# A four-block transformer on one core: the second block's expert weights in half-matrices of four experts, its slots' chain reordered, two query products moved

**Profiler page.** How to read it: one execution, slowest core, us unless ns; L and a number is a source line. 1 busy time by engine, 2 the same in 40 slices (tenths; PEclk the granted TensorE clock), 3 DMA queues, 4 the chain that set the end, 5 groups by cost and what they waited for, 6 DMA issues and landing times.

```text
span 2390.1 us, 42495 instructions
## 1 busy us (share of the span) xinstructions
PE 2263.4 (95%) x16306; PEld 1325.7 (55%) x16306; DVE 1639.2 (69%) x4249; ACT 1253.6 (52%) x2822; POOL 733.7 (31%) x730
## 2 busy tenths in 40 slices
PE   8999999998997999989899999999999999999998
PEld 3333333334633867766566666666666656665665
DVE  6788888885501845668776677667766776777654
ACT  4666666664221522247666656665565565565540
POOL 3343332220111411144433333333323333333311
PEclk7999999999999999999999999999999999999999
DMA  7444433324197020000000000000001000000001
GB/s 239 154 143 129 118 114 117 120 83 162 78 390 314 2 89 19 28 29 11 6 5 6 5 2 6 6 3 30 14 6 52 8 12 23 19 5 23 22 21 39
DMA packets 72073, 158.44 MB, mean 66 GB/s; under 512 B 6640, under 2 KB 49504, under 8 KB 64320
## 3 DMA queue, kind: packets, MB, share of 16 engines
q1 hardware_dynamic: 69312, 146.55, 17.5%
q0 software_dynamic: 2560, 9.18, 1.7%
HBM read 116.39 MB, written 35.13 MB: 63 GB/s over the span
## 4 chain that ended last, share of the span: by engine, by line
PE 70%; DVE 16%; DMA 5%; ACT 4%; issue 3%; POOL 2%; SPq 0%; POOLq 0%; DVEq 0%; ACTq 0%
PE banks L2022 9%; PE banks L2000 7%; PE banks L1881 6%; PE banks L1895 5%; PE banks L232 4%; PE banks L272 4%; PE banks L245 4%; PE banks L1925 3%; PE banks L1982 3%; PE banks L1940 2%; DVE arena L2556 2%; DVE arena L481 2%; DMA arena<-in_e_Wg 2%; PE banks L1907 2%; PE banks L298 2%
## 5 line engine op out<-in xcount | busy, mean ns | idle before, releaser
L481 DVE TENSOR_REDUCE arena<-banks 128x1 f32<-128x512 f32 x512 | 323.5, 682 | 69.3 <-PE banks L232 69.2
L393 ACT ACTIVATE arena<-banks 128x512 f32<-128x512 f32 x512 | 279.9, 595 | 142.5 <-PE banks L245 140.3
L2022 PE MATMUL banks<-arena 128*128 128x512 f32 x640 | 295.0, 597 | 5.9 <-DVE arena L2260 5.9
L2104 ACT ACTIVATE arena<-arena 128x256 f32<-128x256 f32 (+1 forms) x512 | 286.3, 562 | 6.6 <-DVE arena L2213 6.2
L2352 POOL TENSOR_TENSOR arena<-arena 128x512 f32<-128x512 f32 x128 | 162.9, 1273 | 410.2 <-DVE arena L2244 410.2
L1881 PE MATMUL banks<-arena 128*128 128x512 f32 x512 | 241.5, 594 | 2.8 <-DVE arena L2244 2.8
L232 PE MATMUL banks<-arena 96*128 96x512 bf16 x512 | 203.6, 401 | 14.0 <-DVE arena L481 12.3
L245 PE MATMUL banks<-arena 128*128 128x512 bf16 x512 | 193.9, 384 | 2.9 <-ACT arena L393 2.2
L2022 PEld LDWEIGHTS banks<-arena 128*128 128x128 f32 x640 | 117.0, 191 | 132.1 <-issue 120.2
L2348 POOL TENSOR_TENSOR arena<-arena 128x16 f32<-128x16 f32 x64 | 187.6, 2931 | 5.3
L2076 ACT ACTIVATE arena<-arena 128x256 f32<-128x256 f32 (+1 forms) x256 | 102.1, 471 | 152.6 <-DVE arena L2189 152.6
(11 more groups left out here) (302 smaller groups left out, 4352.1 us busy)
## 6 DMA issues: line engine op xcount, KB each, us to landing
arena<-in_e_W SPq DMA_DIRECT2D x32, 1024.0 KB, 13.1
arena<-stacks SPq DMA_DIRECT2D x64, 384.0 KB, 4.6
arena<-in_e_Wg SPq DMA_DIRECT2D x16, 1024.0 KB, 14.9
stacks<-arena SPq DMA_DIRECT2D x32, 384.0 KB, 2.5
stacks<-arena SPq DMA_DIRECT2D x32, 256.0 KB, 2.8
arena<-dens POOLq DMA_DIRECT2D x32, 256.0 KB, 4.7
arena<-in_xT SPq DMA_DIRECT2D x8, 512.0 KB, 7.5
stacks<-arena SPq DMA_DIRECT2D x32, 128.0 KB, 2.7
```

The source lines that it names most:

```text
L393: e.activation(ex[:, j], self.psum[:, self.exp_bank1(k)], ACT.Exp).then_inc(s["a_e"], 1)
L481: e.tensor_reduce(split(self.maxima[n % 2][:, 0:16], TILES, UNIT)[:, t, j:j + 1], self.psum[:, k % 3], AX.X, ALU.max, negate=True).then_in ...
L2022: i = e.matmul(bank, weights[:, c], self.hT[:, c], start=c == 0, stop=c == 1)
L2104: k = e.activation(pr[:, h, at:], pr[:, h, at:], ACT.Exp, bias=mx[:, h:h + 1], scale=rn[:, h:h + 1], accum_out=den[:, h:h + 1])
```

**Old kernel.**

| what | value |
|---|---|
| measured time, median | 2394.83 us |
| the profiled execution's own time | 2391.94 us |
| its span in the profile | 2390.1 us |
| TensorE busy / VectorE busy | 2263.4 us (95%) / 1639.2 us (69%) |
| granted TensorE clock, whole span | 0.984 |
| slots' chain from the end of the head products to the first expert product | 643.6 to 654.4 us |
| expert stage | 654.4 to 764 us |
| first scores of the tokens | from 769.47 us |
| ScalarE's table load ahead of the first exp (line L1082) | at 773.63 us, 1.28 us |
| first exp, first scaled product of the softmax finished by GpSimd | 774.92 us, 779.94 us |

**Task.**

```python
def _mha(q, k, v, Wq, bq, Wk, bk, Wv, bv, Wo, bo):      # 16 heads of 16
    qh, kh, vh = (q @ Wq + bq), (k @ Wk + bk), (v @ Wv + bv)   # each split in heads
    attn = softmax(einsum('bqhd,bkhd->bhqk', qh, kh) / sqrt(16))
    return einsum('bhqk,bkhd->bqhd', attn, vh).reshape(Bq, Lq, 256) @ Wo + bo

q = broadcast_to(slot_query, (Bx, 16, 256))
o = q + _mha(q, x, x, d_Wq, d_bq, d_Wk, d_bk, d_Wv, d_bv, d_Wo, d_bo)
os = o.reshape(Bx, 16, 1, 256)
h = _layernorm(os, e_ln_g, e_ln_b)
u = silu(einsum('besd,edf->besf', h, e_W1) + e_b1)      # e_W1: 16 x 256 x 1024
g = silu(einsum('besd,edf->besf', h, e_Wg) + e_bg)      # e_Wg: 16 x 256 x 1024
y = einsum('besf,efd->besd', u * g, e_W2) + e_b2        # e_W2: 16 x 1024 x 256
o = o + y.reshape(Bx, 16, 256)
out = _mha(x, o, o, c_Wq, c_bq, c_Wk, c_bk, c_Wv, c_bv, c_Wo, c_bo)
```

**Change tried.** The expert weights are laid out in DRAM as 24 pieces of 2 MB, each with one half of one kind of matrix of four experts: hidden columns for `e_W1` and `e_Wg`, hidden rows for `e_W2`. The ring has five places of 2 MB (as large in all), three of them loaded early, and each place is released after its own half's products. The product u*g, its transposes and the down projection go by halves too. In the slots' chain, query unit 0 is cut in two around the output product `h_mm` 2, three units instead of four are made there, and GpSimd's eight additions of the bias `c_bo` wait for the transposed, normalised slots. The expert bias `e_b2` is added before the experts instead of behind them. The keys' product, its eviction and the block form `kblk` come ahead of the values' eviction, in banks 6 and 7. An exp of one column is put ahead of the pipeline, and the last two query units (14 and 15, those of the last sequence) move from the experts into the first two slots, behind `c_vo`.

```diff
-RING2, EARLY2 = 10, 6
-ORDER2 = [(m, 4 * q + j) for q in range(4) for m in ("e_W1", "e_Wg", "e_W2") for j in range(4)]
+
+RING2, EARLY2, PLACE2 = 5, 3, 4096
+ORDER2 = [(m, 2 * q + n) for q in range(4) for m in ("e_W1", "e_Wg", "e_W2") for n in range(2)]
...
-FIRST_QUERIES = 4
+FIRST_QUERIES, EXPERT_QUERIES = 3, 14
...
+    def tensor2_query_half(self, e, w, unit, c):
+        b, f = QUERIES[unit]
+        if c == 0:
             w.wait_ge("l_cw", 64)
             w.wait_ge("q_x", unit)
-            for c in range(CHUNKS):
-                i = e.matmul(self.psum[:, 7], self.W2["c_Wq"][:, c, f * P:(f + 1) * P], self.xT[:, b, c, 1:], start=c == 0, stop=c == 1)
-            i.then_inc(self.s["q_mm"], 1)
+        return e.matmul(self.psum[:, 7], self.W2["c_Wq"][:, c, f * P:(f + 1) * P], self.xT[:, b, c, 1:], start=c == 0, stop=c == 1)
...
-        self.tensor2_queries(e, w, (0,))
+
+        self.tensor2_query_half(e, w, 0, 0)
         w.wait_ge("h_v", 1)
         for g in range(4):
             i = e.matmul(ps[:, 0, 0:256], self.headsT[:, g], self.wo_d[g // 2][:, g % 2], start=g == 0, stop=g == 3)
         i.then_inc(s["h_mm"], 1)
-        self.tensor2_queries(e, w, (1, 2))
+        self.tensor2_query_half(e, w, 0, 1).then_inc(s["q_mm"], 1)
+        self.tensor2_queries(e, w, (1,))
...
-        self.tensor2_queries(e, w, (3,))
+        self.tensor2_queries(e, w, (2,))
...
+                    weight = self.landed2(w, 6 * q + bank)
                     for k in range(CHUNKS):
                         for j in range(4):
-                            o = 12 * q + 4 * which + j
-                            w.wait_ge("l_e%d" % (o % RING2), 16 * (o // RING2 + 1))
-                            e.matmul(ps[32 * j:32 * j + 32, bank], hT[:, k, 4 * q + j], split(self.ring2[o % RING2], CHUNKS, HIDDEN)[:, k, n * 512:(n + 1) * 512],
-                                     start=k == 0, stop=False, skip_group_check=True)
+                            e.matmul(ps[32 * j:32 * j + 32, bank], hT[:, k, 4 * q + j], split(weight[:, j], CHUNKS, 512)[:, k], start=k == 0, stop=False, skip_group_check=True)
...
-            w.wait_ge("x_mul", q + 1)
             for n in range(2):
+                w.wait_ge("x_mul", 2 * q + n + 1)
...
-            w.wait_ge("x_hidT", 2 * q + 2)
             if q:
                 w.wait_ge("x_out", q)
-            for f in range(8):
-                for j in range(4):
-                    o = 12 * q + 8 + j
-                    w.wait_ge("l_e%d" % (o % RING2), 16 * (o // RING2 + 1))
-                    i = e.matmul(ps[32 * j:32 * j + 32, 6, 0:256], hidT[:, f, 32 * j:32 * j + 32], split(self.ring2[o % RING2], 8, 256)[:, f],
-                                 start=f == 0, stop=f == 7, skip_group_check=True)
-            i.then_inc(s["x_down"], 1)
+            for n in range(2):
+                w.wait_ge("x_hidT", 2 * q + n + 1)
+                weight = self.landed2(w, 6 * q + 4 + n)
+                for f in range(4):
+                    for j in range(4):
+                        i = e.matmul(ps[32 * j:32 * j + 32, 6, 0:256], hidT[:, 4 * n + f, 32 * j:32 * j + 32], split(weight[:, j], 4, 256)[:, f],
+                                     start=n + f == 0, stop=n * f == 3, skip_group_check=True)
+                i.then_inc(s["x_down"], 1)
...
-        w.wait_ge("x_out", 5)
+        w.wait_ge("x_out", 4)
+        w.wait_ge("q_x", EXPERT_QUERIES)
         for n, name in enumerate(("c_Wk", "c_Wv")):
             for f in range(CHUNKS):
                 for c in range(CHUNKS):
-                    i = e.matmul(ps[:, n, f * P:(f + 1) * P], W[name][:, c, f * P:(f + 1) * P], self.oT[:, c], start=c == 0, stop=c == 1)
+                    i = e.matmul(ps[:, 6 + n, f * P:(f + 1) * P], W[name][:, c, f * P:(f + 1) * P], self.oT[:, c], start=c == 0, stop=c == 1)
             i.then_inc(s["k_mm"], 1)
-        w.wait_ge("k_kv", 2)
...
-                w.wait_ge("q_x", 2 * SEQS)
+                w.wait_ge("q_x", 2 * a + 2)
...
+                if a < 2:
+                    w.wait_ge("k_kv", 2)
+                    self.tensor2_queries(e, w, (EXPERT_QUERIES + a,))
             if 0 <= c < SEQS:
                 w.wait_ge("c_aT", 2 * c + 2)
                 w.wait_ge("c_cp", c + 1)
                 for pair in range(2):
                     if c:
                         w.wait_ge("c_x", 2 * (c - 1) + pair + 1)
+                    else:
+                        w.wait_ge("q_x", len(QUERIES))
...
+    def landed2(self, w, o):
+        w.wait_ge("l_e%d" % (o % RING2), 16 * (o // RING2 + 1))
+        return split(self.ring2[o % RING2], 4, PLACE2 // 4)
...
+        e.activation(self.st2[:, 10:11], self.ident[:, 0:1], ACT.Exp)
...
+                if a < 2:
+                    self.scalar2_queries(e, w, (EXPERT_QUERIES + a,))
...
-        e.tensor_copy(self.oT, split(ps[:, 5, 0:256], CHUNKS, P)).then_inc(s["h_v"], 1)
+
+        for c in range(CHUNKS):
+            bias = repeated(split(S("e_b2T"), CHUNKS, SLOTS2)[:, c], SEQS)
+            i = e.tensor_tensor(split(self.oT[:, c], SEQS, SLOTS2), split(ps[:, 5, c * P:(c + 1) * P], SEQS, SLOTS2), bias, ALU.add)
+        i.then_inc(s["h_v"], 1)
         w.wait_ge("h_v", 4)
         for q in range(4):
-            w.wait_ge("x_act", 4 * q + 4)
-            e.tensor_tensor(self.u2, self.u2, self.g2, ALU.mult).then_inc(s["x_mul"], 1)
-            w.wait_ge("x_down", 2 * q + 1)
+            for n in range(2):
+                half = slice(n * 512, (n + 1) * 512)
+                w.wait_ge("x_act", 4 * q + 3 + n)
+                e.tensor_tensor(self.u2[:, half], self.u2[:, half], self.g2[:, half], ALU.mult).then_inc(s["x_mul"], 1)
+            w.wait_ge("x_down", 3 * q + 2)
...
-        w.wait_ge("x_out", 4)
-        for c in range(CHUNKS):
-            out = split(self.oT[:, c], SEQS, SLOTS2)
-            i = e.tensor_tensor(out, out, repeated(split(S("e_b2T"), CHUNKS, SLOTS2)[:, c], SEQS), ALU.add)
-        i.then_inc(s["x_out"], 1)
-        for n, (bias, scale) in enumerate((("c_bk", 0.25), ("c_bv", 1.0))):
-            w.wait_ge("k_mm", n + 1)
-            for f in range(CHUNKS):
-                i = e.tensor_scalar(self.kvT[:, n, f], ps[:, n, f * P:(f + 1) * P], S(bias)[:, f:f + 1], scale, ALU.add, ALU.mult)
-            i.then_inc(s["k_kv"], 1)
-        w.wait_ge("k_kv", 2)
+        w.wait_ge("k_mm", 1)
+        self.vector2_kv(e, 0, "c_bk", 0.25)
+        w.wait_ge("k_kv", 1)
         for f in range(CHUNKS):
             kb = split(self.kvT[:, 0, f], SEQS, SLOTS2).unsqueeze(2).to_broadcast([P, SEQS, 2, SLOTS2])
             i = e.tensor_tensor(split(self.kblk[:, f].rearrange("p b c -> p (b c)"), SEQS, 2, SLOTS2), kb, spread(repeated(S("pair_of"), SEQS), [P, SEQS, 2, SLOTS2]), ALU.mult)
         i.then_inc(s["c_kb"], 1)
+        w.wait_ge("k_mm", 2)
+        self.vector2_kv(e, 1, "c_bv", 1.0)
...
+        w.wait_ge("h_hT", 1)
...
-            q, which = o // 12, o % 12 // 4
-            if which < 2:
-                w.wait_ge("x_up", 4 * q + 2 * which + 2)
+            q, half = o // 6, o % 6
+            if half < 4:
+                w.wait_ge("x_up", 4 * q + half + 1)
             else:
-                w.wait_ge("x_down", 2 * q + 1)
+                w.wait_ge("x_down", 3 * q + half - 3)
...
-    for n in ("e_W1", "e_Wg", "e_W2"):
-        big[n] = np.stack([_chunked(w) for w in D[n]])
+
+    for n in ("e_W1", "e_Wg"):
+        big[n] = np.stack([_chunked(w) for w in D[n]]).reshape(4, 4, 128, 2, 2, 512).transpose(0, 4, 2, 1, 3, 5).reshape(8, 128, 4096)
+    big["e_W2"] = np.stack([_chunked(w) for w in D["e_W2"]]).reshape(4, 4, 128, 2, 1024).transpose(0, 3, 2, 1, 4).reshape(8, 128, 4096)
```

More of the change, by code:

```diff
@@ L163, in layout1 @@
         self.maxima = [r.take(32) for _ in range(2)]
-        assert r.at >= self.R + 11296 + 2048 * EARLY2
+        assert r.at >= self.R + 11296 + PLACE2 * EARLY2
         self.w1proj = split(r.take(512), 2, CH)
@@ L805, in layout2 @@
         self.hid2 = Columns(self.arena, wide, wide + HIDDEN).take(HIDDEN)
-        r = Columns(self.arena, self.ring2_at, self.ring2_at + RING2 * 2048)
-        self.ring2 = [r.take(2048) for _ in range(RING2)]
+        r = Columns(self.arena, self.ring2_at, self.ring2_at + RING2 * PLACE2)
+        self.ring2 = [r.take(PLACE2) for _ in range(RING2)]
         r = Columns(self.arena, self.R + 22336, r.at)
@@ L860, in tensor2_queries @@
         for unit in units:
-            b, f = QUERIES[unit]
+            self.tensor2_query_half(e, w, unit, 0)
+            self.tensor2_query_half(e, w, unit, 1).then_inc(self.s["q_mm"], 1)
+    def tensor2_query_half(self, e, w, unit, c):
+        b, f = QUERIES[unit]
+        if c == 0:
             w.wait_ge("l_cw", 64)
             w.wait_ge("q_x", unit)
-            for c in range(CHUNKS):
-                i = e.matmul(self.psum[:, 7], self.W2["c_Wq"][:, c, f * P:(f + 1) * P], self.xT[:, b, c, 1:], start=c == 0, stop=c == 1)
-            i.then_inc(self.s["q_mm"], 1)
```

(28 more changed lines are left out.)

**After the run.** The edit hardly moved the run time (-0.47%).

The changed kernel takes 2384.23 us (median of 8 runs, 2380.17 to 2393.15), the kernel before 2395.88 us (8 runs, 2393.54 to 2400.45): 11.65 us less, a ratio of 0.9953 with a 95% interval of 0.994 to 0.9966. The two profiled executions differ by only 7.7 us in span (2390.1 and 2382.4), because the first block, whose code is the same, happened to take 3.3 us longer in the one after. So all stages are compared here from one event, in one profiled execution of each kernel: the start of the slots' value product (64 small matmuls, at 641.67 us before and at 644.97 us after).

What follows compares the result with a forecast made beforehand. The expert stage was taken as bound by weight loads, the rest by TensorE. Gains of 4.9 (restart), 2.3 (tail), 2.1 (bias, values) and 0.9 (table load) less 3 (query units) gave 7.2 us: 2387.5 us, range 2383.5 to 2391.5.

Steps and rivals of the forecast that it cites:

- the experts are bound by the loads, and that an earlier refill moves everything: Expert stage: weight loads stand still until the first place is released; an earlier restart should shift everything behind it.
- The forecast of 4.9 us earlier: First refill of the expert ring: 2.9 us from release by halves, 2.0 us from a shorter chain to the products.
- GpSimd's bias additions held VectorE up: Chain ahead of the experts: VectorE's 2.21 us instruction ran beside GpSimd's additions, which now wait; part of 2.0 us.
- loads and rate stay as they are: Expert weight loads: the remaining 38 MB keep their rate, 419 GB/s before the change.
- the tail behind the last weights gets 2.3 us shorter: Down projection: only half stays behind the last landing, 1.8 us at full clock, 3.7 at half; gain 1.4 to 3.3.
- the expert bias and the values leave the chain, 2.1 us: Behind the experts: bias addition (0.5 us) and the values' product and eviction (about 1.6 us) leave the chain.
- the two query units cost 3 us in the first slots: First slots: units of 1.9 us each nearly fit at full clock, lose up to 7 us at 1.2 GHz; 3 taken.
- The table load, 0.9 us: First softmax: the table load saves 0.9 us ahead of the first exp.
- The forecast's strongest way to a slower kernel: Last experts to second slot: TensorE's clock falls, pieces +7 us, queries 7 us, about 2398 us; chance of slower 0.03.
- the rest passes the gain on one to one: Behind the first slots: the TensorE-bound rest passes on the whole 7.2 us gain.

**Why the time fell by more than predicted.**

**Main cause.** In the expert stage 38 MB of weights come in after the first products, at 421 to 428 GB/s with all 16 DMA engines busy, and nothing moves before the first place of the ring is released. The change issues the first refill 4.5 us earlier, counted from the start of the slots' value product, ahead of the experts (14.05 us instead of 18.6), and the last weights land 6.0 us earlier. Behind them u*g, its transposes and the down projection now go by halves, and the down projection starts 2.5 us before the last landing instead of 0.4 us before it. With everything by halves put back alone, the kernel took 2393.01 us (the kernel before, measured beside it, 2396.94), which is 7.2 us over the changed kernel by the ratios, and the next block began 7.3 us later; the whole change is worth 11.5 us there. This is the one part whose share shows in the measured times. The other shares below are distances in one profiled execution of each kernel: with the old order ahead of the experts, the coarser release, the units put back or rows of 8 KB, the ratios to the kernel before (0.9931 to 0.9961) cannot be told from the changed kernel's 0.9953.

The forecast was a gain of 7.2 us, from 2394.83 to 2387.5 us, and the range 2383.5 to 2391.5; 2384.23 lies near its lower end. By the distances, the 4.3 us that are missing from the forecast are 4.0 from the first slots (a loss of 2.1 forecast, a gain of 1.9 measured) and 1.5 from the rate of the loads, less 1.2 on the other terms.

**That the experts are bound by the loads, and that an earlier refill moves everything: right.** With the release put back alone to two halves, the refill came 2.85 us later, the first scores 2.6 and the next block 3.9. The last weights landed 3.7 us later there, but with less work of TensorE behind them (2.1 us instead of 3.1). The forecast of 4.9 us earlier measured 4.5: the order ahead of the experts gave 1.7 us where 2.0 was forecast, the release by halves 2.85.

**That GpSimd's bias additions held VectorE up: right.** The normalising instruction took 2.21 us beside them and 0.48 us without, and 2.21 again with the old order put back. The Trainium skill ("SBUF — State Buffer", section "SBUF: two separate sides") says that VectorE with two SBUF operands and GpSimd reading SBUF take turns on a shared port pair, each for a whole instruction. By that the wait would be what is left of one addition of about 2 us. The trace agrees: the VectorE instruction started 0.06 us behind the first addition (1.99 us), took 1.73 us more than alone, and ended 0.3 us after that addition.

**That loads and rate stay as they are: wrong by a little.** From the first refill to the last landing it took 98.4 us before and 97.0 after. Rows of 16 KB instead of 8 KB brought 428 GB/s instead of 421 over 80 us. With the pieces loaded in rows of 8 KB again it was 421 GB/s and 98.3 us, but the first scores came only 0.3 us later. The Trainium skill ("DMA: Bandwidth & Descriptors", section "Where 436 GB/s comes from") puts the ceiling of the fabric at 435 GB/s. By that both layouts are within 4% of it; the trace agrees, with 436 GB/s in the best windows of 5 us. The same section says that the HBM side, at about 358 GB/s, binds transfers between HBM and SBUF; the measured 421 and 428 GB/s are above that, and the measurement decides.

**That the tail behind the last weights gets 2.3 us shorter: right in size.** From the last landing to the end of the down projection it took 5.1 us before and 3.1 after, 2.0 gained. But more than half stayed behind the landing: the first half, at 1.2 GHz, was still running when the last weights landed. The chain of waits goes through the landing of the last `e_Wg` and from there through the engines: 15.1 us from it to the end of the down projection before, 12.9 after. The price of the low clock is about 1 us, an estimate from the run with the release by two halves, where TensorE waited for the landing and then needed 2.1 us instead of 3.1.

**That the expert bias and the values leave the chain, 2.1 us: right in kind.** The stretch from the down projection to the first scores went from 5.66 to 4.02 us, 1.6 gained. No run undid this part alone.

**That the two query units cost 3 us in the first slots: wrong, and the step that missed most.** The forecast said that at full clock they nearly fit beside the first softmax, that at 1.2 GHz TensorE becomes the limit and loses up to 7 us, and took 3 us between the two. Both cases were seen, the first with no cost, the second with 1.4 us. What the runs showed, as the time from the first scores to the first output product: 15.4 us before, 13.5 after, where the clock was 1.00. In the changed kernel the transposes behind the units began 0.06 us after their input was ready. With the units alone put back among the experts it was 15.1 us, the scores of the second sequence took 3.64 us instead of 1.99, and the next block began 1.9 us later (2388.2 us measured, ratio 0.9961, not apart from the changed kernel's 0.9953). In two runs that kept the units but reached the slots later (release by two halves, old order ahead of the experts) the clock fell behind the first scores all the same, one unit took 3.0 and 3.1 us instead of 1.9, and it was 14.8 us. There TensorE had no wait left, and the transposes began 1.4 us after their input: TensorE was the limit, as forecast, but only briefly, since the clock was back with the next scores. Without the units it was not, in the one execution that shows it. Why the clock did not fall at all in the changed kernel, in the one with rows of 8 KB and in the one with the halves undone is open: no run isolated it. The traces show one difference: in these three the last down projection ran through without a wait, while in the three changed kernels whose clock fell TensorE had waited in the middle of it for the last weights, 1.54 us (release by two halves), 2.95 (old order) and 2.94 (units put back). So up to 1.3 us of the gain beyond the forecast may be luck: 13.5 us where the clock held, 14.8 where it fell.

**The table load, 0.9 us: right, but passed on to the output product only with a full clock.** Until GpSimd finished the first softmax product it took 10.5 us from the first scores before (769.47 to 779.94), and 9.6 in the changed kernel and in all five runs. No run put the load back alone. With the units put back and the load still ahead, TensorE at 1.2 GHz reached the output product only 0.3 us earlier than before.

**The forecast's strongest way to a slower kernel** was a clock that falls in the last experts and stays low. Its first half came: over 675 to 755 us the clock was 0.91 instead of 1.00, for the same busy time (70.9 and 71.1 us). It cost about 1 us (above), because the loads went on meanwhile, and in the changed kernel it was over when the first scores began.

**That the rest passes the gain on one to one: right.** It was 11.5 us at the next block's first projection and 11.0 at the end.

**The parts do not add up.** Undone one by one they cost 7.3 (halves), 3.6 (chain) and 1.9 us (query units) at the next block, 12.8 together, with the bias and the keys' order not counted, where the whole is 11.5. 1.3 us of the 3.6 and 1.6 us of the 1.9 were lost between the first scores and the first output product, where the clock had fallen; that is 2.9 us, more than the difference of 1.3.

**What to carry to other kernels.**

Where a ring of buffers feeds an engine and the queue stands still before the first release, the time to that release is worth as much as work on the path: release in the smallest piece that is used up by itself, and clear the chain that leads to the first use. Before added work is priced, look at TensorE's waits in that stretch, at both clocks: the same two products cost nothing where the clock was full and 1.4 us where it had fallen. Look at which wait ends the stage, too: 1.3 us of faster loads gave 0.3 here, because TensorE was not done when they landed. And a gain of half a per cent is read best from an event at the start of the changed part, since an unchanged stage ahead of it can move the total by as much.

**What the runs showed that was not expected.**

- The unchanged first block moves from run to run by as much as the whole change: in seven profiled executions the slots' value product began at 640.7 to 652.5 us, while the rest from the next block's first projection to the end took 1545.2 to 1547.1 us.
- The two kinds of piece load at different rates in the same queue: 428 GB/s in rows of 16 KB, 421 in rows of 8 KB, both with a DMA share of 1.01. After a pause the first large DMA moves 139 and then 328 GB/s in its first two stretches of 2 us, two of half the size 82 and 401: in 4 us within 4% of each other.
- Among five kernels with the same code from the first scores on, the clock fell behind those scores in two and not in three, which makes 14.8 or 13.5 us to the first output product: a part that is undone can add 1.3 us in a stage that it does not touch.
